# Causal attention on one core: a quad of row sums moved from GpSimd to TensorE, a copy moved from VectorE to ScalarE, the end of a group spread, and another order of groups

## The diff under test

In groups 5, 6 and 7 the last quad before the diagonal isn't added on GpSimd; the fold multiplies its probabilities by ones, 16 products more, and its buffer comes free only with the fold. The copy of pv into ot moves from VectorE to ScalarE. VectorE's three steps at the end of a group, which stood together behind the maxima of a quad, stand behind the first three maxima of the quad after. The groups come in another order, and the maxima's rows are turned in a quad that doesn't follow a turn of outputs.

```diff
 def attend(nc, K, S, out):
-    ORDER = (7, 0, 6, 1, 5, 2, 4, 3)
+    ORDER = (1, 6, 3, 5, 0, 7, 2, 4)
     QUADS = NG * (NG + 1) // 2
     OFFS = QUADS - NG
     MAXES = TPG * QUADS
...
     MROWS = 2
     LOADS = 7 * DMA
+    SUMMED = (5, 6, 7)
     quads = [(k, g, q) for k, g in enumerate(ORDER) for q in range(g + 1)]
     chunks = [(k, g, t, c) for k, g in enumerate(ORDER) for t in range(TPG) for c in range(g + 1)]
     ends = {chunks.index((k, g, TPG - 1, g)): k for k, g in enumerate(ORDER)}
...
         _, g, q = quads[n % QUADS]
         return q == g
+    def pooled(n):
+        _, g, q = quads[n % QUADS]
+        return q < (g - 1 if g in SUMMED else g)
+    POOLED = sum(pooled(n) for n in range(QUADS))
+    def adds(n):
+        return POOLED * (n // QUADS) + sum(pooled(m) for m in range(n % QUADS))
     def offs(n):
...
     for n in range(2 * QUADS):
         if ended(n):
             at = n + 2
-            while at in fold_after or at in turn_in or at in rows_at:
+            while at in fold_after or at in turn_in or at - 1 in turn_in or at in rows_at:
                 at += 1
             rows_at[at] = ended(n)
     assert max(rows_at) < 2 * QUADS
...
         def off_at(i, n):
             return OFFS + 2 * OFFS * i + offs(n)
+        def add_at(i, n):
+            return POOLED + 2 * POOLED * i + adds(n)
         def fold_at(i, n):
...
                     for t in range(j, TPG):
                         pe.matmul(num[t * HD:(t + 1) * HD, :], vh[h][:, TPG * g + j, :], p[:, j, t * P:(t + 1) * P],
                                   start=(g == 0 and j == 0), stop=(j == t), skip_group_check=True)
+                if g in SUMMED:
+                    for j in range(TPG):
+                        for t in range(TPG):
+                            pe.matmul(den[t * HD:(t + 1) * HD, :], K["ones_hd"][:, :],
+                                      pt[(c - 1) % RING][:, j, t * P:(t + 1) * P], start=(j == 0), stop=False,
+                                      skip_group_check=True)
                 for j in range(TPG):
                     for t in range(j, TPG):
                         last = pe.matmul(den[t * HD:(t + 1) * HD, :], K["ones_hd"][:, :], p[:, j, t * P:(t + 1) * P],
-                                         start=(j == 0), stop=(g == 0 and j == t), skip_group_check=True)
+                                         start=(j == 0 and g not in SUMMED), stop=(g == 0 and j == t), skip_group_check=True)
                 if g > 0:
-                    pe.wait_ge(sum_done, off_at(i, c))
+                    pe.wait_ge(sum_done, add_at(i, c))
                     for half in range(2):
                         for t in range(TPG):
                             last = pe.matmul(den[t * HD:(t + 1) * HD, :], K["ones_hd"][:, :],
...
         @block.scalar
         def _(act):
+            act.sem_inc(o_copied, 1)
             def rows(kk, b, k):
...
                 for j in blocks:
                     act.wait_ge(st_ready, TPG * n + j + 1)
                     if j == 0 and i is not None:
-                        if diagonal(old):
-                            act.wait_ge(fold_done, fold_at(i, old + 1))
+                        if not pooled(old):
+                            act.wait_ge(fold_done, fold_at(i, old + (1 if diagonal(old) else 2)))
                         else:
                             act.wait_ge(pv_done, off_at(i, old + 1))
-                            act.wait_ge(sum_done, off_at(i, old + 1))
+                            act.wait_ge(sum_done, add_at(i, old + 1))
                     w = width(quad, j)
                     act.activation(pt[r % RING][:, j, w], st[(TPG * r + j) % BANKS][:, w], ACT.Exp,
                                    scale=SCALE).then_inc(p_ready, 1)
+            def copy_products(i, n):
+                h, (k, g, q) = n // QUADS, quads[n % QUADS]
+                act.wait_ge(pv_done, off_at(i, n + 1))
+                act.wait_ge(fold_done, NG + 2 * NG * i + NG * h + k - 1)
+                act.activation(ot[k % 2][:, :], pv[:, :], ACT.Copy).then_inc(o_copied, 1)
             def unload_fold(i, kk, n):
                 act.wait_ge(fold_done, fold_at(i, n + 1))
...
                     if n in turn_in:
                         h, k = group(turn_in[n])
                         unload_fold(i, group0 + h * NG + k, turn_in[n])
+                    if n >= 1 and last_values(n - 1):
+                        copy_products(i, n - 1)
                     exps(i, quad0 + n + 1, n + 1, range(2, TPG))
                     if n in rows_at:
                         h, k = rows_at[n]
...
         @block.vector
         def _(dve):
             dve.sem_inc(fold_read, 1)
-            dve.sem_inc(o_copied, 1)
             def max_chunk(at, c):
                 k, g, t, kc = chunks[c]
...
                     return e // MAXES, ends[e % MAXES], e
                 return None
-            def copy_products(i, n):
-                h, (k, g, q) = n // QUADS, quads[n % QUADS]
-                dve.wait_ge(pv_done, off_at(i, n + 1))
-                dve.wait_ge(fold_done, NG + 2 * NG * i + NG * h + k - 1)
-                dve.tensor_copy(ot[k % 2][:, :], pv[:, :]).then_inc(o_copied, 1)
-            def add_output(own, i, h, k):
+            def add_output(own, i, h, k, step):
                 kk, g = 2 * NG * i + h * NG + k, ORDER[k]
                 products, totals = (turned[:, s, :].rearrange("p (t d) -> p t d", d=HD) for s in range(2))
-                dve.wait_ge(turn_done, kk + 2)
-                own.step(dve.reciprocal(rec[:, :], totals[:, :, 0]))
-                own.step(dve.tensor_tensor(quot[:, :, :], products,
-                                           rec[:, :].unsqueeze(2).to_broadcast([P, TPG, HD]), ALU.mult))
-                if k == 0:
-                    dve.wait_ge(y_loaded[h], DMA * (i + 1))
-                y = yh[h][:, TPG * g:TPG * (g + 1), :]
-                dve.tensor_tensor(y, y, quot[:, :, :], ALU.add).then_inc(fold_read, 1)
-                if k == NG - 1:
-                    dve.wait_ge(fold_read, kk + 2)
-                    dve.sem_inc(out_ready, 1)
+                if step == 0:
+                    dve.wait_ge(turn_done, kk + 2)
+                    own.later(dve.reciprocal(rec[:, :], totals[:, :, 0]))
+                elif step == 1:
+                    own.wait()
+                    own.later(dve.tensor_tensor(quot[:, :, :], products,
+                                                rec[:, :].unsqueeze(2).to_broadcast([P, TPG, HD]), ALU.mult))
+                else:
+                    own.wait()
+                    if k == 0:
+                        dve.wait_ge(y_loaded[h], DMA * (i + 1))
+                    y = yh[h][:, TPG * g:TPG * (g + 1), :]
+                    dve.tensor_tensor(y, y, quot[:, :, :], ALU.add).then_inc(fold_read, 1)
+                    if k == NG - 1:
+                        dve.wait_ge(fold_read, kk + 2)
+                        dve.sem_inc(out_ready, 1)
             for c in range(AHEAD):
                 max_chunk(c, c)
...
                 steps = 2 * NG * 2
                 own = Own(dve, dve_step, i * steps)
                 for n in range(2 * QUADS):
-                    for p, h, c in maxima(n):
+                    for j, (p, h, c) in enumerate(maxima(n)):
                         max_chunk(2 * MAXES * i + p, c)
+                        if j < 3 and n - 1 in turn_in:
+                            add_output(own, i, *group(turn_in[n - 1]), j)
                         if group_end(p):
                             eh, k, e = group_end(p)
                             group_max(2 * MAXES * i + e + 1, group0 + eh * NG + k, k)
-                    if last_values(n):
-                        copy_products(i, n)
-                    if n in turn_in:
-                        add_output(own, i, *group(turn_in[n]))
-                add_output(own, i, 1, NG - 1)
+                if 2 * QUADS - 1 in turn_in:
+                    for step in range(3):
+                        add_output(own, i, *group(turn_in[2 * QUADS - 1]), step)
+                for step in range(3):
+                    add_output(own, i, 1, NG - 1, step)
                 assert own.n == steps
         @block.gpsimd
...
             for b in range(2):
                 pool.memset(kst[b][ROWS:ROWS + MROWS, :].bitcast(F32), 1.0).then_inc(ones_set, 1)
             pool.wait_ge(ones_set, 2)
-            pool.sem_inc(sum_done, OFFS)
+            pool.sem_inc(sum_done, POOLED)
             def add(own, out, a, b):
                 own.step(pool.tensor_tensor(out, a, b, ALU.add))
...
             for k in range(ahead_groups):
                 negate(own, k, k)
             first = own.n
-            steps = 2 * (2 * OFFS - (NG - 1)) + 2 * NG
+            steps = 2 * (2 * POOLED - (NG - 1)) + 2 * NG
             with pool.Fori(0, HEADS // 2) as i:
                 group0, quad0 = 2 * NG * i, 2 * QUADS * i
                 own = Own(pool, pool_step, steps * i + first)
...
```

(2 more changed lines are left out.)

## The program it belongs to

```python
xn = _layernorm(x, axis=-1)
x = x + _L0_attn_ref(xn, w_qkv, b_qkv) + _L0_ffn_ref(xn, w_gate_up, w_proj)
...
scores = jnp.einsum('bhqd,bhkd->bhqk', q, k) / norm
scores = jnp.where(causal, scores, mask_value)
attn = jax.nn.softmax(scores, axis=-1)
out = jnp.einsum('bhqk,bhkd->bhqd', attn, v)
```

## Baseline

| what | value |
|---|---|
| time, median of 3 runs (lowest to highest) | 3667.64 us (3663.8 to 3670.11) |
| profiled execution: time, span | 3664.79 us, 3663.0 us |
| TensorE matmul busy | 3262.5 us (89%) |
| VectorE busy | 2304.6 us (63%) |
| ScalarE busy | 1707.1 us (47%) |
| GpSimd busy | 2319.3 us (63%) |
| 300 us of attention (2300 to 2600): TensorE, VectorE, ScalarE, GpSimd busy | 277.90, 204.26, 157.79, 242.36 us |
| granted TensorE clock in that stretch | 0.95 |

### Its profile

How to read it: one execution, slowest core, us unless ns; L and a number is a source line. 1 busy time by engine, 2 the same in 40 slices (tenths; PEclk the granted TensorE clock), 3 DMA queues, 4 the chain that set the end, 5 groups by cost and what they waited for, 6 DMA issues and landing times.

```text
span 3663.0 us, 71530 instructions
## 1 busy us (share of the span) xinstructions
PE 3262.5 (89%) x22313; PEld 2289.3 (62%) x22333; DVE 2304.6 (63%) x4040; ACT 1707.1 (47%) x3389; POOL 2319.3 (63%) x1372
## 2 busy tenths in 40 slices
PE   4767659999999799989989989998999998999998
PEld 3545448888888556656556656565565655655655
DVE  6888863333333377666666666676766766666666
ACT  3444433333333145545555555554555555555554
POOL 3454532222222267877888878887887788787887
PEclk9888879999999889999999999999999999999999
DMA  5647463111111401020220210202202012022020
GB/s 175 230 167 229 166 238 141 46 46 46 46 46 46 112 15 35 19 54 2 53 54 2 53 32 23 53 2 54 53 1 54 14 41 54 2 53 54 2 53 7
DMA packets 245964, 235.40 MB, mean 64 GB/s; under 512 B 203680, under 2 KB 203680, under 8 KB 234528
## 3 DMA queue, kind: packets, MB, share of 16 engines
q1 hardware_dynamic: 245600, 230.98, 22.8%
HBM read 142.87 MB, written 88.08 MB: 63 GB/s over the span
## 4 chain that ended last, share of the span: by engine, by line
PE 32%; POOL 20%; issue 7%; DVE 4%; POOLq 1%; ACT 1%; DMA 0%; DVEq 0%; SPq 0%; ACTq 0%
POOL acc L1208 20%; PE mx L949 8%; PE st L972 8%; PE pv L986 6%; PE misc L1006 3%; DVE pmax L1137 3%; PE misc L1002 2%; PE misc L1012 2%; PE misc L960 1%; PE misc L998 1%; ACT p L1104 1%; PE mx L952 1%; DVE quot L1168 1%; PE misc L1021 0%; PE st L975 0%
## 5 line engine op out<-in xcount | busy, mean ns | idle before, releaser
L1137 DVE TENSOR_REDUCE pmax<-mx 128x1 f32<-128x512 f32 (+3 forms) x2352 | 1372.3, 637 | 700.1 <-PE mx L949 668.7
L1208 POOL TENSOR_TENSOR acc<-acc,p 128x1024 f32<-128x1024 f32 x672 | 1596.8, 2376 | 136.1 <-POOL acc L1208 94.7
L1104 ACT ACTIVATE p<-st 128x512 f32<-128x512 f32 (+3 forms) x2308 | 1146.1, 567 | 1006.0 <-PE st L972 735.0
L949 PE MATMUL mx<-kst,qst 96*128 96x512 f32 (+3 forms) x2352 | 966.7, 414 | 105.3 <-DVE pmax L1137 81.6
L972 PE MATMUL st<-qst,kst 98*128 98x512 f32 (+3 forms) x2308 | 971.8, 421 | 25.2 <-issue 25.0
L972 PEld LDWEIGHTS st<-qst,kst 98*128 98x128 f32 x2308 | 454.0, 197 | 423.2 <-ACT p L1104 214.1
L949 PEld LDWEIGHTS mx<-kst,qst 96*128 96x128 f32 x2352 | 468.7, 200 | 219.0 <-DVE pmax L1137 135.0
L986 PE MATMUL pv<-p,vh 128*32 128x512 f32 x3584 | 492.4, 622 | 0.0
L668 PE MATMUL gu<-m_x_hi,wt 128*128 128x512 f32 x1024 | 399.8, 390 | 24.5 <-DMA wt<-w_ternary 24.5
L669 PE MATMUL gu<-m_x_lo,wt 128*128 128x512 f32 x1024 | 399.6, 390 | 0.0
L726 POOL TENSOR_TENSOR sqa<-sqa,sq 128x512 f32<-128x512 f32 x120 | 156.9, 1308 | 271.2 <-ACT sq L709 271.2
(11 more groups left out here) (113 smaller groups left out, 4090.6 us busy)
## 6 DMA issues: line engine op xcount, KB each, us to landing
qst<-qk_split SPq DMA_DIRECT2D x51, 512.0 KB, 7.9
kst<-qk_split SPq DMA_DIRECT2D x51, 512.0 KB, 12.6
qk_split<-e_hi SPq DMA_DIRECT2D x64, 256.0 KB, 2.0
qk_split<-e_lo SPq DMA_DIRECT2D x64, 256.0 KB, 2.2
wq<-w_mlp SPq DMA_DIRECT2D x9, 1536.0 KB, 9.5
w_ternary<-wqo SPq DMA_DIRECT2D x8, 1536.0 KB, 6.4
wt<-w_ternary SPq DMA_DIRECT2D x7, 1536.0 KB, 22.3
xg<-x SPq DMA_DIRECT2D x9, 1024.0 KB, 12.2
```

Source lines behind the costliest of these rows:

```text
L949: last = pe.matmul(mx[c % MX_BANKS][:, 0:w], qst[b][0:ROWS, q], kst[b][0:ROWS, kc * G:kc * G + w], start=True, stop=not diag)
L1104: act.activation(pt[r % RING][:, j, w], st[(TPG * r + j) % BANKS][:, w], ACT.Exp, scale=SCALE).then_inc(p_ready, 1)
L1137: dve.reduce_max(pmax[k % 2][:, t, kc:kc + 1], mx[c % MX_BANKS][:, 0:w], axis=AX.X).then_inc(mx_read, 1)
L1208: own.step(pool.tensor_tensor(out, a, b, ALU.add))
```

## On the chip

The edit saved 1.1% of the run time.

The kernel after takes 3623.05 us (median of 4 runs, 3622.54 to 3623.58) against 3665.72 us for the kernel before in the same comparison (3659.05 to 3670.11): ratio 0.9885, 95% interval 0.9873 to 0.9897. It is 42.7 us faster, 1.15%. The forecast was 3570 us, so the kernel is faster as forecast, by less than half as much.

A forecast was written before the change was run, and what follows sets the result against it. TensorE was taken to set attention's pace, but not alone: GpSimd held 20% of the chain. 3668 - 90 - 70 + 31 + 10 = 3549 us; as some waits hide each other, likeliest 3570 us, range 3490 to 3640.

The forecast's parts named there:

- the order of the groups: New order of the groups: said to mix long and short ones differently, and given nothing in the sum.
- the three moves that the prediction counted: Sums from GpSimd to TensorE (-90, +31 us), VectorE's steps laid between maxima (-70 us, with the copy's leaving), copies on ScalarE (+10 us).
- 90 us of relief: GpSimd in groups 5, 6, 7: 96 of 784 additions go, a proportional cut of its chain time; 60 to 120 us.
- 31 us of price: TensorE's fold: 16 products in 0.65 us, 48 times, at full clock, all on its path.
- GpSimd's 730 us on the chain: Attention stage: 20% of the span, where the chain that ended last runs through GpSimd's additions of the probabilities.
- 70 us with the copy's leaving: VectorE's end of a group: three steps between maxima and the 0.69 us copy gone give back 70 of 194 us.
- The 194 us from which the term was taken: TensorE's waits for VectorE at the maxima: 77 us for the maxima and 117 us for their weight loads.
- its way to a slower kernel: Fold waits for later yh addition and ScalarE's copy, about 1 us in 128 groups, GpSimd's chain merely moves: about 3700 us; slower 0.08.
- 10 us of cost: ScalarE: 112 copies delay two exponentials by over half a microsecond each; 10 us allowed.
- ScalarE has room: ScalarE was said to have room for 112 copies, though they delay two exponentials each.

## Review

### Why the prediction was right in direction and wrong in size

**The main cause of the gain is the order of the groups, which the prediction gave nothing.** The new order (with the rule that moves the turn of the maxima's rows), put on the kernel before by itself, took 3603.75 us against 3658.74, ratio 0.9834 (0.981 to 0.9858). That is more than the whole change gained (0.9885). So the right direction was luck: the three moves that the prediction counted, put on top of the new order, made the kernel slower by about 19 us (3623.05 against 3603.75, 0.9885 against 0.9834).

How the order gains is shown only in part. In the old order group 7 comes behind groups 4 and 3 where one head follows another: 14 of 17 quads in a row give GpSimd additions, 25 in all of 2.38 us, and it falls behind. The negated maxima that TensorE waits for stand in the same queue behind the additions, so TensorE stops until GpSimd has caught up: 15 additions lie on the chain there, from 2617.01 to 2656.1 us, and then the negated maxima and the turn of the rows. The new order puts group 7 behind groups 5 and 0, the latter with no addition. With the order alone TensorE's matmuls waited 27.0 us for negated maxima instead of 48.5 (in 2200 us), 57.2 us for VectorE's maxima instead of 76.7, and 19.3 instead of 4.4 for the last sums in the fold, 26 us less in all. A quad in the stretch to the fold of group 7 took 3.8 to 4.2 us instead of 4.2 to 4.3 (where no change of the loop's turn falls in it), and GpSimd's share of the chain rose from 20% to 34%, so GpSimd's falling behind in group 7 is not the whole of it. How much of the 55 us the rule for the rows has wasn't measured apart.

Behind a stop of TensorE its clock fell too, for which the prediction had no term. In the kernel before, TensorE was busy for 3.19 of the 6.70 us up to 2656.7 us, waiting for negated maxima; from there to 2660.1 us the granted clock was 0.50, the lower of its two levels (1.2 of 2.4 GHz), where it had been 1.00, and scores and maxima followed each other every 0.43 us instead of 0.24. From 1400 to 3580 us the granted clock was 0.96 before and with the order alone, 0.98 in the kernel after, and 0.99 with the copy alone put back on VectorE. An estimate from these: a hundredth of clock in 2180 us is worth up to 22 us, if TensorE sets the pace all the time. No run takes this apart from the waits.

**The moved sums: forecast 90 us of relief and 31 us of price, measured 53 and 43, and nothing on top of the order.** The prediction cut GpSimd's 730 us on the chain in proportion to the additions that go, because "the cut sits in the long groups, where the chain runs through GpSimd". That is the step that failed. The chain runs there, but it leaves GpSimd at the negated maxima, and the dropped quad comes after them in group 7. With the additions left out and made nowhere, the stretch to the fold of group 7 was as long as before (43.6 us against 42.1 at the start of the loop's turn, 33.8 against 33.2 in the middle), and the kernel gained 52.6 us in all. About two thirds of that lie in the stretch to the fold of group 4, where VectorE's addition to yh no longer runs into a whole addition of GpSimd (0.98 us instead of 2.41), which the prediction didn't reckon with. The products were mis-sized: a batch of 16 was taken at the 0.65 us of one row of the chain with 16 instructions; the runs with and without them differ by 42.7 us, 0.89 us a batch. That row was misread: a product is two instructions in the trace, so it shows the eight products over the accumulator, and its time has the end of the last one in it. In the trace of after the 32 instructions of one batch take 0.88 us on the chain. So the sums alone gained 10 us (3653.02 against 3662.98). On top of the order they made 3600.27 us out of 3603.75, within the intervals: GpSimd went from 34% to 7% of the chain, TensorE from 22% to 47%. The two engines were nearly tied, and the work went from one to the other.

**VectorE's steps between the maxima: forecast 70 us with the copy's leaving, measured nothing.** With the three steps back in one block the kernel after took 3623.14 us, against 3623.05. The 194 us from which the term was taken added the waits of matmuls and of their weight loads, which are in large part the same stalls, so there was less to win. And the step that spreading would shorten the wait failed: with the steps spread the maxima's weight loads wait 88.4 us for VectorE, in one block 69.8 (in 2180 us), and the matmuls behind them 40.3 and 44.1 us, nearly the same. What the spreading did take away, 25 us of wait for the negated maxima, came back in the fold: the addition to yh frees the bank in which the fold is made, it now comes a quad later, and the fold waits 44.3 us for it. The prediction named this wait as its way to a slower kernel, at about 1 us in each of 128 groups. The trace has it in 23 of about 120 groups; it ate a gain and made no loss.

**The copy on ScalarE: allowed 10 us of cost, measured 24 to 28 in all.** With the copy alone back on VectorE the kernel took 3595.24 us, against 3623.05. "ScalarE has room" was read from its busy share, 157.79 of 300 us. But ScalarE's exponentials are in a loop with TensorE's scores: three banks, each to be emptied before the next score. 0.61 us in the middle of this loop delays TensorE: the scores' matmuls waited 17.5 us for ScalarE in 2180 us, and none with the copy back, whereas with VectorE's 0.69 us behind the maxima of a quad the maxima's matmuls waited no longer (32.2 us against 40.3).

The parts in one sum, by medians: the order -55, the sums on top -3, the steps spread with the copy still on VectorE -5 (both within the intervals), the copy on ScalarE +28, together -35; the whole change measured -43, and the difference lies in the kernel before, which varied from 3658.7 to 3665.7 us between the comparisons.

### What to carry to other kernels

Where engines walk one static list, look at what small instruction ends a long stretch of the chain and what stands in the queue ahead of it: work that is taken out behind that instruction shortens nothing there, and another order of the list, which costs no instruction, may do more than moving work. Where two engines are nearly tied, work moved from one to the other is paid in full on the second. What GpSimd is spared can pay in another engine's instruction that no longer runs into it. Before a copy goes to the engine with the lower busy share, see whether that engine is in a short loop with the one that sets the pace; idle time in such a loop isn't room.

### What the runs showed of the hardware

The addition to yh on VectorE, 128x128 with two inputs in SBUF, took from 0.28 to 2.23 us in the kernel after, and 0.29 to 2.44 us in the one before, always the same work. Two cases from after, VectorE's and GpSimd's rows in order of time:

```profile
2593.16 2.38 POOL L1240 TENSOR_TENSOR acc<-acc,p 128x1024 f32<-128x1024 f32 x1
...
2593.85 1.84 DVE L1203 TENSOR_TENSOR yh<-yh,quot 128x128 f32<-128x128 f32 x1
```

```profile
2646.00 2.38 POOL L1240 TENSOR_TENSOR acc<-acc,p 128x1024 f32<-128x1024 f32 x1 [0.16 <-POOL acc L1240]
...
2648.04 0.48 DVE L1203 TENSOR_TENSOR yh<-yh,quot 128x128 f32<-128x128 f32 x1
```

Both began while an addition of GpSimd was running, and both ended 0.14 to 0.15 us after it (2595.54 and 2595.69; 2648.38 and 2648.52). The same holds, at 0.15 us, for every such addition that began under one of GpSimd's and took over 0.3 us, 104 of 128 in this trace and 88 in the one before; the others took 0.28 to 0.29 us. The instruction waits for GpSimd and shows the wait as busy time. The maxima in between, which read PSUM, keep their 0.68 us. The Trainium skill, in "SBUF — State Buffer", section "SBUF: two separate sides", has a pair of ports that VectorE, for an instruction with two inputs in SBUF, and GpSimd hold exclusively for a whole instruction each, whichever starts first; the traces here agree. For this kernel the traces make it plain why spreading the steps didn't make the addition short: with GpSimd busy for 1583.90 of 2180 us in the kernel after, wherever it is put it mostly meets one.
